# Attention values and softmax sums of one head in one matmul, V beside ones

## What was changed

The buffer of V gets 128 columns for each key tile and key/value head: 64 of V and 64 of ones, V first for the first head of a pair, ones first for the second. One matmul of 128 columns then gives a head's values and its sums (broadcast over 64 rows) in one bank; a step has two such matmuls, one for each head and bank. At the end of a group VectorE copies both banks to SBUF at full height, ScalarE takes the logarithm of the sums in two half-height operations out of these copies, now after the copies and one step later, and VectorE multiplies in two half-height operations, now behind the masks and copies of the same turn. ScalarE writes V in two strided copies for each key tile, and GpSimd writes the ones.

```diff
@@ -232,13 +232,14 @@
     wo_t = [at(f"wo{m}", 4 * KB * m, 2048, BF16) for m in range(16)]
     att = [at(f"att{h}", (64 + 16 * h) * KB, 16 * 512, BF16) for h in range(2)]
     kbuf = at("kbuf", 96 * KB, 4 * T, BF16)
-    vbuf = at("vbuf", 104 * KB, 64 * 64, BF16)
+    vbuf = at("vbuf", 104 * KB, 64 * 128, BF16)
     e_t = [at(f"e{k}", (120 + 2 * k if k < 4 else 182 + 2 * (k - 4)) * KB, 1024, BF16) for k in range(NE)]
     xbuf = at("xbuf", 128 * KB, 16 * T, BF16)
     wq_t = [at(f"wq{k}", (160 + 4 * k) * KB, 2048, BF16) for k in range(WQ)]
     q_t = [at(f"q{k}", (176 + k) * KB, 512, BF16) for k in range(NQ)]
     rec_t = [at(f"rec{k}", (186 + 2 * k) * KB, 512, F32) for k in range(2)]
     xa_t = [at(f"xa{k}", (192 + 2 * k) * KB, 512, F32) for k in range(2)]
+    xc_t = [at(f"xc{k}", (196 + 2 * k) * KB, 512, F32) for k in range(2)]
 
     r_t = [at("r0", 128 * KB, 16 * 512, F32), at("r1", 96 * KB, 16 * 512, F32)]
     rb_t = [at(f"rb{k}", (192 + k) * KB, 512, BF16) for k in range(2)]
@@ -338,7 +339,7 @@
     wkv3 = wkv.rearrange("p (k n) -> p k n", k=16)
     k3 = kbuf.rearrange("p (t n) -> p t n", t=4)
     v4 = vbuf.rearrange("p (t g n) -> p t g n", t=8, g=8)
-    v3 = vbuf.rearrange("p (t n) -> p t n", t=8)
+    vpair = vbuf.rearrange("p (t g n) -> p t g n", t=8, g=4)
     e3 = [e.rearrange("p (a n) -> p a n", a=2) for e in e_t]
     wq3 = [w.rearrange("p (k j) -> p k j", k=16) for w in wq_t]
     wo3 = [w.rearrange("p (k j) -> p k j", k=16) for w in wo_t]
@@ -381,7 +382,7 @@
                 else:
                     t.wait_ge(wo_in[m], 16)
                     if m == 0:
-                        t.wait_ge(ve_att, 32 if h == 1 else GROUP_AT[(15, 0)] + 1)
+                        t.wait_ge(ve_att, 64 if h == 1 else 2 * GROUP_AT[(15, 0)] + 2)
             if kind == "q":
                 w, x = wq3[m % WQ][:, k, :], xb[:, k, 512 * h:512 * h + 512]
             else:
@@ -408,17 +409,13 @@
             p, h = GROUPS[gi]
             c0 = first_col(h, kt)
             if kt == 0 and gi >= 1:
-                t.wait_ge(ve_dr, gi)
-                t.wait_ge(sc_ln, gi)
+                t.wait_ge(ve_dr, 2 * gi)
             if on_diagonal(n):
                 t.wait_ge(ve_mask, MASKS[n])
             else:
                 t.wait_ge(sc_e, n + 1)
             for a in range(2):
-                t.matmul(pX[0][64 * a:64 * a + 64, c0:512], v4[:, kt, 2 * (p // 4) + a, :], e3[n % NE][:, a, c0:512],
-                         start=(kt == 0), stop=(kt == 4 * h + 3))
-            for a in range(2):
-                i = t.matmul(pX[1][64 * a:64 * a + 64, c0:512], ones128[:, 0:64], e3[n % NE][:, a, c0:512],
+                i = t.matmul(pX[a][:, c0:512], v4[:, kt, 2 * (p // 4) + a, :], e3[n % NE][:, a, c0:512],
                              start=(kt == 0), stop=(kt == 4 * h + 3))
             i.then_inc(pe_pv, 1)
 
@@ -453,7 +450,7 @@
         for k in range(16):
             job(0, k)
         t.wait_ge(sc_v, 8)
-        t.wait_ge(gp_ones, 2)
+        t.wait_ge(gp_ones, 4)
         for d in range(NS // 2 + 1):
             if d < NS // 2:
                 scores(2 * d)
@@ -620,16 +617,19 @@
     def scalar_program(s):
         for kt in range(8):
             s.wait_ge(pe_kv, 8 * (kt // 4) + 4 + kt % 4 + 1)
-            s.copy(out=v3[:, kt, :], in_=bank[4 + kt % 4]).then_inc(sc_v, 1)
+            src = bank[4 + kt % 4].rearrange("p (g a d) -> p g a d", g=4, a=2)
+            s.copy(out=vpair[:, kt, :, 0:64], in_=src[:, :, 0, :])
+            s.copy(out=vpair[:, kt, :, 192:256], in_=src[:, :, 1, :]).then_inc(sc_v, 1)
 
         def logarithm(gi):
-            s.wait_ge(pe_pv, LAST[gi] + 1)
+            s.wait_ge(ve_dr, 2 * gi + 2)
             if gi >= 2:
-                s.wait_ge(ve_att, gi - 1)
-            s.activation(out=rec_t[gi % 2][:, :], in_=pX[1], func=AF.Ln).then_inc(sc_ln, 1)
+                s.wait_ge(ve_att, 2 * gi - 2)
+            s.activation(out=rec_t[gi % 2][0:64, :], in_=xa_t[gi % 2][64:128, :], func=AF.Ln).then_inc(sc_ln, 1)
+            s.activation(out=rec_t[gi % 2][64:128, :], in_=xc_t[gi % 2][0:64, :], func=AF.Ln).then_inc(sc_ln, 1)
 
         def reciprocal(gi):
-            s.wait_ge(sc_ln, gi + 1)
+            s.wait_ge(sc_ln, 2 * gi + 2)
             s.activation(out=rec_t[gi % 2][:, :], in_=rec_t[gi % 2][:, :], func=AF.Exp, scale=-1.0).then_inc(sc_rec, 1)
 
         for n in range(NS + 6):
@@ -642,9 +642,9 @@
                 s.activation(out=e3[n % NE][:, :, c0:512], in_=pS[:, n % 2, :, c0:512], func=AF.Exp,
                              scale=0.125).then_inc(sc_e, 1)
             for gi in range(32):
-                if LAST[gi] + 2 == n:
+                if LAST[gi] + 3 == n:
                     logarithm(gi)
-                if LAST[gi] + 3 == n:
+                if LAST[gi] + 4 == n:
                     reciprocal(gi)
 
 
@@ -652,7 +652,7 @@
             n = 16 * h + m
             s.wait_ge(ve_f, NQ_JOBS + n + 1)
             if n == 0:
-                s.wait_ge(ve_att, 32)
+                s.wait_ge(ve_att, 64)
             if n >= 2:
                 s.wait_ge(pe_u, n - 1)
             s.copy(out=rb_t[m % 2][:, :], in_=r3[h][:, m, :])
@@ -763,21 +763,20 @@
         def drain(gi):
             v.wait_ge(pe_pv, LAST[gi] + 1)
             if gi >= 2:
-                v.wait_ge(ve_att, gi - 1)
+                v.wait_ge(ve_att, 2 * gi - 2)
             v.tensor_copy(out=xa_t[gi % 2][:, :], in_=pX[0]).then_inc(ve_dr, 1)
+            v.tensor_copy(out=xc_t[gi % 2][:, :], in_=pX[1]).then_inc(ve_dr, 1)
 
         def apply(gi):
             p, h = GROUPS[gi]
             v.wait_ge(sc_rec, gi + 1)
-            v.wait_ge(ve_dr, gi + 1)
-            v.tensor_tensor(out=at3[h][:, p, :], in0=xa_t[gi % 2][:, :],
-                            in1=rec_t[gi % 2][:, :], op=ALU.mult).then_inc(ve_att, 1)
+            for a, src in ((0, xa_t), (1, xc_t)):
+                rows = slice(64 * a, 64 * a + 64)
+                v.tensor_tensor(out=at3[h][rows, p, :], in0=src[gi % 2][rows, :], in1=rec_t[gi % 2][rows, :],
+                                op=ALU.mult).then_inc(ve_att, 1)
 
         take(0)
         for d in range(NS // 2 + 4):
-            for gi in range(32):
-                if LAST[gi] + 5 == 2 * d:
-                    apply(gi)
             if d < NS // 2:
                 for j, k in FILLS[d]:
                     if k == 15:
@@ -788,6 +787,9 @@
                         mask(n)
                 if 2 * d - 1 == LAST[STEPS[2 * d - 1][0]]:
                     drain(STEPS[2 * d - 1][0])
+            for gi in range(32):
+                if LAST[gi] + 5 == 2 * d:
+                    apply(gi)
         v.wait_ge(pe_c, 1)
         v.tensor_copy(out=cz[:, :], in_=pM[0][:, 0:16]).then_inc(ve_c, 1)
         for j, k in REST:
@@ -925,6 +927,9 @@
             load_q(p)
         g.memset(ones128, 1.0).then_inc(gp_ones, 1)
         g.memset(eps[:, :], float(EPS)).then_inc(gp_ones, 1)
+        for half in range(2):
+            g.wait_ge(gp_ones, 2 + half)
+            g.memset(vpair[:, 4 * half:4 * half + 4, :, 64:192], 1.0).then_inc(gp_ones, 1)
 
         next_q, next_o = WQ, 0
         for gi in range(32):
```

## The program it belongs to

```python
q = (hidden_states @ Wq.T).reshape(B, Q, NUM_HEADS, HEAD_DIM)
k = (hidden_states @ Wk.T).reshape(B, Q, NUM_KV_HEADS, HEAD_DIM)
v = (hidden_states @ Wv.T).reshape(B, Q, NUM_KV_HEADS, HEAD_DIM)
k = jnp.repeat(k, rep, axis=2)
v = jnp.repeat(v, rep, axis=2)
scores = jnp.einsum('bqhd,bkhd->bhqk', q, k) / np.sqrt(HEAD_DIM).astype(np.float32)
scores = jnp.where(mask[None, None, :, :], scores, neg)
probs = jax.nn.softmax(scores.astype(jnp.float32), axis=-1).astype(q.dtype)
out = jnp.einsum('bhqk,bkhd->bqhd', probs, v).reshape(B, Q, -1)
return out @ Wo.T
```

## The kernel as it stood

| what | value |
|---|---|
| time, median of 3 | 1969.38 us (1968.33 to 1970.07) |
| the profiled execution's own time | 1969.99 us |
| its span, slowest core (core 1) | 1968.5 us; cores 1950.0 to 1968.5 us |
| TensorE busy | 1848.3 us (94%), 9026 matmuls |
| VectorE busy | 390.8 us (20%), 635 operations |
| ScalarE busy | 478.8 us (24%), 723 operations |
| TensorE, 100 to 340 us | busy 212.1 of 240 us, granted clock 1.00 |
| ScalarE, 100 to 340 us | busy 157.4 of 240 us |
| VectorE, 100 to 340 us | busy 82.9 of 240 us |

### Its profile

How to read it: one execution, slowest core, us unless ns; L and a number is a source line. 1 busy time by engine, 2 the same in 40 slices (tenths; PEclk the granted TensorE clock), 3 DMA queues, 4 the chain that set the end, 5 groups by cost and what they waited for, 6 DMA issues and landing times.

```text
span 1968.5 us, 24582 instructions; the slowest of 8 cores (1950.0 to 1968.5 us)
## 1 busy us (share of the span) xinstructions
PE 1848.3 (94%) x9026; PEld 808.7 (41%) x9026; DVE 390.8 (20%) x635; ACT 478.8 (24%) x723; POOL 179.3 (9%) x292
## 2 busy tenths in 40 slices
PE   5998889999879999999999999999989999999994
PEld 2333333344334444444444444444433444444441
DVE  0133333227351110111111111101144000000008
ACT  0166667554211111111111111111143000000001
POOL 3000000012500000000000000000000000000000
PEclk9999999999889999999999999999999999999997
DMA  9425640615978787878787878778761455445424
GB/s 147 72 44 87 97 75 1 182 35 95 150 135 95 94 94 90 95 88 95 90 96 90 97 91 95 93 91 96 87 76 28 74 94 91 70 83 94 83 54 171
DMA packets 85266, 178.02 MB, mean 90 GB/s; under 512 B 12288, under 2 KB 45184, under 8 KB 85152
## 3 DMA queue, kind: packets, MB, share of 16 engines
q0 software_dynamic: 40064, 130.29, 50.3%
q1 hardware_dynamic: 45088, 46.17, 12.3%
HBM read 273.01 MB, written 12.59 MB: 145 GB/s over the span
## 4 chain that ended last, share of the span: by engine, by line
PE 83%; DVE 4%; issue 4%; DMA 4%; ACT 3%; POOL 1%; SPq 0%; DVEq 0%; ACTq 0%; POOLq 0%
PE ps L549 22%; PE ps L533 22%; PE ps L611 20%; PE ps L389 9%; PE ps L402 2%; DMA wkv<-wkv 2%; DVE zmix L860 2%; ACT e L642 2%; PE ps L418 2%; PE ps L519 1%; DMA zin<-zst 1%; PE ps L421 1%; PE ps L565 1%; DVE yt L888 1%; PE ps L446 1%
## 5 line engine op out<-in xcount | busy, mean ns | idle before, releaser
L549 PE MATMUL ps<-xm,wslot 128*128 128x512 bf16 x2048 | 465.9, 380 | 0.0
L533 PE MATMUL ps<-xm,wslot 128*128 128x512 bf16 x2048 | 465.5, 380 | 0.0
L611 PE MATMUL ps<-zmix,wslot 128*128 128x512 bf16 x2048 | 457.0, 379 | 0.9 <-DVE zmix L860 0.9
L549 PEld LDWEIGHTS ps<-xm,wslot 128*128 128x128 bf16 x2048 | 200.9, 98 | 243.6 <-issue 3.8
L533 PEld LDWEIGHTS ps<-xm,wslot 128*128 128x128 bf16 x2048 | 200.7, 98 | 242.6 <-issue 2.0
L611 PEld LDWEIGHTS ps<-zmix,wslot 128*128 128x128 bf16 x2048 | 200.1, 98 | 243.1 <-issue 1.8
L852 DVE SCALAR_TENSOR_TENSOR hact<-ps,fmisc,silu 128x512 bf16<-128x512 f32 x128 | 96.0, 750 | 775.6 <-ACT silu L702 775.6
L702 ACT ACTIVATE silu<-ps,fmisc 128x512 f32<-128x512 f32 x128 | 88.2, 689 | 368.0 <-PE ps L549 368.0
L692 ACT CAST zt<-ps 128x512 bf16<-128x512 f32 x128 | 75.1, 587 | 404.4 <-PE ps L519 401.4
L642 ACT ACTIVATE e<-ps 128x1024 bf16<-128x1024 f32 x192 | 148.5, 809 | 86.0 <-PE ps L402 85.7
L389 PE MATMUL ps<-xbuf,wq 128*128 128x512 bf16 x512 | 126.4, 381 | 1.4 <-DVE kbuf L741 1.4
(11 more groups left out here) (81 smaller groups left out, 863.7 us busy)
## 6 DMA issues: line engine op xcount, KB each, us to landing
wslot<-wu POOLq DMA_DIRECT2D x68, 512.0 KB, 10.8
wslot<-wg POOLq DMA_DIRECT2D x68, 512.0 KB, 8.4
wslot<-wd POOLq DMA_DIRECT2D x64, 512.0 KB, 5.5
zmix<-zt SPq DMA_DIRECT2D x256, 64.0 KB, 8.2
wq<-wq POOLq DMA_DIRECT2D x16, 512.0 KB, 5.2
wo<-wo POOLq DMA_DIRECT2D x16, 512.0 KB, 10.0
r<-x SPq DMA_DIRECT2D x8, 1024.0 KB, 10.1
y<-yt SPq DMA_DIRECT2D x32, 256.0 KB, 2.5
```

The lines of the kernel that those rows point to most:

```text
L533: mm = t.matmul(pU[i % 2], w93[at_u % SLOTS][:, k, :], xm3[half][:, k, :], start=(k == 0), stop=(k == 15))
L549: mm = t.matmul(pG[i % 2], w93[at_g % SLOTS][:, k, :], xm3[half][:, k, :], start=(k == 0), stop=(k == 15))
L611: mm = t.matmul(pU[d % 2], w93[at_d % SLOTS][:, v % 16, :], z3[half][:, v, :], start=(v == 0), stop=(v == 63))
```

## Timing with the edit

Change in run time: +1.6%.

| what | before | after |
|---|---|---|
| time of undisturbed executions | 1968.3 to 1970.2 us | 2001.0 to 2003.8 us |
| ratio to before, 95% interval | | 1.0165 (1.0148 to 1.0183) |
| its profiled execution, span of the slowest core | 1968.5 us | 1999.4 us |
| TensorE matmuls, busy | 9026, 1848.3 us | 8642, 1844.1 us |
| ScalarE, VectorE busy | 478.8, 390.8 us | 505.8, 432.1 us |

The kernel became slower by 1.65%, some 32 us. (The median of all four executions after, 2115 us, holds two with a lower clock on one die, which no comparison here uses.) Of the 32.8 us between the mean spans, 27.3 lie in the attention stretch, 2.4 behind it and 3.1 ahead of it.

What follows compares the result with a forecast made beforehand. TensorE was taken to set the pace, idle about 29 of 250 us. Terms of 5 to 8 us less, 3 to 6 more and about 2 more were summed as -8 to +3, likeliest -3: 1966 us, range 1959 to 1976.

Steps and rivals of the forecast that it cites:

- A step streams as many columns as before: Attention values on TensorE: paired 64-column matmuls already run side by side, 0.24 us for two; only instructions and weight loads halve.
- The new matmuls save 5 to 8 us: Attention values on TensorE: 0.05 to 0.08 us saved for each of 96 pairs of steps.
- ScalarE's added logarithm mostly falls into idle time: Group ends: most added work hides, but the logarithm, waiting for both copies, costs 0.1 to 0.2 us a group, 3 to 6 us.
- The logarithm costs 0.60 us: ScalarE, each of 32 groups: one added logarithm of 0.60 us.
- The second copy holds back first masks a little: VectorE at group ends: the added copy, 0.69 us, can hold back first masks; no separate size given for the delay.
- the output projection waits once: First output projection on TensorE: one wait for two late multiplications, about 2 us.
- moving the multiplications behind the masks gives a little back: VectorE at group ends: putting the multiplication after the masks returns a little time, no size given.
- The adverse case that was named: Whole second logarithm and half the second copy reach TensorE each group: 30 us less 6, about 1993 us.

## Review

### Why the prediction was wrong

Forecast: 1966 us (1959 to 1976), 3 us faster than before, with a 0.26 chance of slower. Measured: a ratio of 1.0165, 32 us slower.

The main cause is ScalarE at the ends of the 32 groups, above all the second logarithm. It stands in the engine's fixed order between exponentials that the next scores wait for, and TensorE's wait for exponentials rose from 10.0 to 37.2 us. The second logarithm and its later place cost 24.7 us together; the new matmuls by themselves gave 5.4 us back. The runs put the attention stretch together piece by piece (mean of 8 cores):

| kernel | stretch, us | step |
|---|---|---|
| before | 273.8 | |
| new matmuls alone | 268.5 | -5.4 |
| and VectorE's second copy and split, later multiplications | 276.4 | +8.0 |
| and the second logarithm, in the old place | 290.7 | +14.3 |
| and both logarithms one step later, out of the copies (the whole change) | 301.1 | +10.4 |

The last two steps together are +24.7 us. Apart from the bank that the second copy reads and the weights of the second head, only ScalarE's logarithms differ between their two ends: TensorE's wait for exponentials rose from 12.2 to 37.2 us, that for masks fell from 23.4 to 22.4. The line between the two is less sharp. In the kernel between them, with both logarithms in the old place, VectorE's copies were of half height and started 0.72 us apart in place of 0.61, and the wait for masks was 25.8 us; by the wait for exponentials alone the second logarithm took 10.0 us and the later place 15.0.

Splitting the logarithm in the old kernel, with nothing else changed, gave +14.8 us, so the second logarithm costs as much there. The price of the later place does depend on it: with the second logarithm cut to 8 columns the stretch was 283.1 us in the old place and 288.5 in the new, 5.4 us in place of 10.4.

Step by step:

1. *A step streams as many columns as before, since the two 64-column halves of a pair already ran side by side.* Right: two steps of 512 and 384 columns took 0.88 us before and 0.85 after.
2. *The new matmuls save 5 to 8 us.* The new matmuls alone shortened the stretch by 5.4 us and the kernel to 0.9976. But the saving was looked for in the wrong place. Inside the values only 0.03 us a pair of steps went. A further 0.10 us went where the values begin behind the fills: six fills and the change to the values took 1.40 us before (200.97 to 202.37), and 1.30 with 128 columns, which is six times the 0.218 us of a fill. The row was at hand before the change: 6 x 0.218 is 1.31, and 1.40 stood beside it. The Trainium skill, TensorEngine Tiling (Array Packing), Key Properties, says that changing the tiling mode, not merely the tile, drains the engine; the 0.10 us that disappeared with the 64-column mode agrees, though no run separates a drain from other costs of the 64-column form. Without TensorE's waits core 1 needed 273.4 - 31.1 = 242.3 us for the stretch before and 269.7 - 36.9 = 232.8 with the new matmuls alone, 9.5 us less; of it 5.8 us were taken back on this core by longer waits for ScalarE and VectorE, which had not become faster.
3. *ScalarE's added logarithm mostly falls into idle time; 3 to 6 us reach the end.* This is the step that failed. With its place it cost 14.3 + 10.4 = 24.7 us, 0.77 us a group. The estimate put most of the added work into idle time (ScalarE was busy for 157 of 240 us) and did not look at where that time lies. ScalarE's gaps lie where it waits for scores; the added work lies where the next scores wait for it. The old logarithm started right at the end of the last values and ran while the next scores were being computed. The new ones have to wait for two copies, 1.4 us after the values, were put behind a whole exponential of 1.02 us for that, and then hold the next one back by 1.3 us. Behind a first-half group TensorE's wait for the next scores grew from 0.32 to 1.28 us, behind a second-half one from nothing to 0.59.
4. *The logarithm costs 0.60 us.* Its effect on the engine is 0.74: one full-height logarithm had the next exponential start 0.49 us after it, two half-height ones out of PSUM 1.23 us, and 1.30 us out of the copies.
5. *The second copy holds back first masks a little, and the output projection waits once, about 2 us.* Right in kind: 8.0 us in all with the multiplications. The one wait was 2.44 us, but the granted clock fell from 1.00 to 0.50 during it, and the seven matmuls behind it took 1.3 us more, which the sum did not have. That moving the multiplications behind the masks gives a little back was not measured by itself.
6. The end of the stage was left out of the sum. Behind the last group little hides the chain of two copies, two logarithms, exponential and two multiplications: TensorE waited 2.91 + 0.84 us for the layer norm's first inputs before and 5.79 + 0.21 us after, 2.3 us more. The part behind the stretch grew by 2.4 us, but that this wait is the cause is not shown: with the new matmuls and VectorE's additions the wait was 3.9 us, little more than before, and the part behind was 1603.5 us, longer than after the whole change (1601.1).
7. The adverse case that was named, a whole second logarithm and half a copy in each group, 1993 us, is what came but for the later place, which took the time to 2001 to 2004 us. It had been given too little weight: one walk through ScalarE's order at one group's end, from the start of the scores (3.17 us to the end of the exponentials, with one logarithm and its inverse among them, against 3.0 us of TensorE's work), would have shown that there was no slack behind a first-half group and that 0.32 us of waiting stood there already.
8. The sum itself was added wrong. Its terms, 5 to 8 us less, 3 to 6 us more and 2 us more, give -3 to +3 us around 0, unless the small gain of the moved multiplication is worth some us; the prediction had -8 to +3 and called -3 likeliest. This did not decide the outcome.

Not settled: where the 3.1 us come from by which the stretch begins later. TensorE's waits for the strided V copies ahead of it are 0.5 to 1.0 us by core, up to 0.6 before; its waits for weights from memory are 9.0 us in the mean of the cores, 7.8 before. With the new matmuls alone it began 0.9 us later, and the old kernel with a split logarithm, which changes nothing ahead of the stretch, began 1.9 us earlier than in the run of before, so this much varies between runs. Neither the second copy, nor the split of the multiplication, nor its move behind the masks was tried by itself.

### What to carry to other kernels

An engine's idle share does not tell whether there is room for one more operation: lay the operation into the engine's order at the place where it will stand, and count from the release of one critical operation to the end of the next. Where a layout change lets TensorE run a little faster but makes another engine's per-group work two operations for one, weigh the second against the first; here -5.4 us stood against +32.7. An operation that moves behind another engine's copies takes a later place too, and the place can cost nearly as much as the operation (10.4 against 14.3 us here).

### What the runs showed of the hardware

- An operation on 64 partitions takes as long as one on 128 (a logarithm of 512 columns out of PSUM 0.59 us against 0.60; VectorE's multiplication 0.68 to 0.69 against 0.69).
- Pairs of half-height operations, the first on partitions from 0 and the second from 64, overlap less with their neighbours. Full-height copies on VectorE start 0.61 us apart (202.84, 203.45), half-height copies 0.72 (212.96, 213.68, shown with the logarithms in their old place), half-height multiplications 0.70 to 0.72. On ScalarE the operation behind the full-height logarithm starts after 0.49 us, behind a half-height one after 0.61 to 0.62. Whether the height does this or the change of the first partition no run separates: a half-height multiplication from partition 0 behind a full-height copy, also from 0, started 0.60 us after it (203.45, 204.05).

```profile
202.84 0.69 DVE L767 COPY xa<-ps 128x512 f32<-128x512 f32 x1 [0.61 <-PE ps L418]
203.45 0.68 DVE L768 COPY xc<-ps 128x512 f32<-128x512 f32 x1
204.05 0.67 DVE L775 TENSOR_TENSOR att<-xa,rec 64x512 bf16<-64x512 f32 x1
204.75 0.69 DVE L775 TENSOR_TENSOR att<-xc,rec 64x512 bf16<-64x512 f32 x1
```

- Even 8 columns are not free: the cut logarithm took 0.17 us out of PSUM and 0.21 out of SBUF, and with it in the old place TensorE waited 15.1 us for exponentials, against 12.2 with one full-height logarithm.
- Going from 128-column to 64-column matmuls cost TensorE about 0.10 us each time, besides the columns (six fills and the change 1.40 us, 1.30 without a change).
- The granted clock fell to 0.50 during a single wait of 2.44 us, with TensorE 80% busy from 330 to 340 us and then idle since 347.61, and was back at 1.00 from 353 us on; the seven matmuls behind the wait took 2.98 us in place of 1.69. In the kernel with the new matmuls alone the clock stayed at 1.00 through a wait of 2.13 us, with TensorE busy for 8.5 of the 9 us up to 349, and the seven matmuls behind it took 1.68 us.
